# Selective scan beside an FP4 feed-forward: C by chunk parity, GpSimd products over two channel blocks, 28 weighed states in place of 20

**Profile.** The page is one execution under the profiler, slowest core; times in us unless marked ns, Lnnn a source line. Parts: engine busy times, 40 slices in busy tenths (PEclk is TensorE's granted clock), DMA queues, the critical chain, the costliest instruction groups (busy, mean ns, idle before and its releaser), DMA issues.

```text
span 5684.8 us, 79958 instructions
## 1 busy us (share of the span) xinstructions
PE 4886.1 (86%) x21764; PEld 3186.2 (56%) x21764; DVE 4871.6 (86%) x6055; ACT 2821.3 (50%) x4591; POOL 3984.9 (70%) x3130
## 2 busy tenths in 40 slices
PE   1799999999998788888888888888888888888867
PEld 1588888888886344444444444444444444444444
DVE  6676676676674399999999999999999999999998
ACT  1111111111111576666666666666667666667654
POOL 4333333333332499899999889989999998989996
PEclk9999999999999899999999999999999999999978
DMA  2111111111112222222232222322223232322221
GB/s 76 32 43 41 41 44 41 41 44 41 41 43 66 65 87 87 92 85 91 83 104 82 87 86 81 109 77 90 86 88 103 78 94 84 99 86 85 80 79 61
DMA packets 273645, 415.04 MB, mean 73 GB/s; under 512 B 31824, under 2 KB 105552, under 8 KB 269152
## 3 DMA queue, kind: packets, MB, share of 16 engines
q1 hardware_dynamic: 273248, 410.62, 22.8%
HBM read 340.23 MB, written 70.29 MB: 72 GB/s over the span
## 4 chain that ended last, share of the span: by engine, by line
DVE 23%; issue 18%; POOL 11%; PE 7%; ACT 7%; DVEq 1%; DMA 0%; POOLq 0%; ACTq 0%; SPq 0%
DVE hs L1159 14%; POOL v L963 8%; DVE acc L1173 8%; ACT decay L1117 3%; PE mm L1275 2%; PE ht L1288 2%; PE mm L1227 1%; DVEq L823 1%; POOL dt L989 1%; POOL sz L985 1%; ACT L1042 1%; POOL hw L971 1%; ACT xc L1042 1%; DVE rtb L1144 1%; PE mm L1244 1%
## 5 line engine op out<-in xcount | busy, mean ns | idle before, releaser
L963 POOL TENSOR_TENSOR v<-u,b_rep 128x512 f32<-128x512 f32 x2048 | 2555.2, 1274 | 201.9 <-DVE hs L1159 188.0
L1117 ACT ACTIVATE decay<-dt,a_neg 128x512 f32<-128x512 f32 x2048 | 1399.5, 688 | 1061.0 <-DVE hs L1159 1033.6
L1288 PEld LDWEIGHTS ht<-ident,hs 128*128 128x128 f32 x6912 | 827.8, 146 | 1503.4 <-issue 629.3
L1288 PE MATMUL ht<-ident,hs 128*128 128x128 f32 x6912 | 1127.5, 288 | 500.8 <-DVE acc L1173 318.6
L1159 DVE TENSOR_TENSOR_SCAN hs<-decay,v 128x512 f32<-128x512 f32 x1024 | 1232.3, 1216 | 152.3 <-POOL v L963 108.4
L1159 DVE TENSOR_TENSOR_SCAN hs<-decay,carry,v 128x512 f32<-128x512 f32 x1024 | 1293.3, 1275 | 26.7 <-ACT decay L1117 17.5
L1173 DVE SCALAR_TENSOR_TENSOR acc<-ht,c_now,acc 128x512 f32<-128x512 f32 x1728 | 1262.1, 730 | 11.9 <-PE ht L1288 11.4
L490 ACT ACTIVATE sg<-gate 128x512 f32<-128x512 f32 (+1 forms) x192 | 108.0, 563 | 1331.7 <-PE up L536 1331.7
L1275 PE MATMUL mm<-w_out,yt 128*128 128x512 f32 x1024 | 517.2, 612 | 43.5 <-ACT xb L1027 26.4
L1227 PE MATMUL mm<-x_in,w_in 128*128 128x512 f32 x1024 | 534.6, 634 | 21.3 <-DMA x_in<-xnt_d 17.8
L1244 PE MATMUL mm<-w_in,x_z 128*128 128x512 f32 x1024 | 507.0, 603 | 0.0
(11 more groups left out here) (126 smaller groups left out, 7655.0 us busy)
## 6 DMA issues: line engine op xcount, KB each, us to landing
b_rep<-ssm_d SPq DMA_DIRECT2D x512, 256.0 KB, 3.4
tap_diag<-tap_d SPq DMA_DIRECT2D x128, 256.0 KB, 3.3
w_out<-in_L_attn_W_out SPq DMA_DIRECT2D x32, 1024.0 KB, 6.9
rtb<-res_d SPq DMA_DIRECT2D x128, 256.0 KB, 4.2
c_rep<-ssm_d SPq DMA_DIRECT2D x320, 64.0 KB, 3.2
xt<-in_L_attn_x SPq DMA_DIRECT2D x64, 256.0 KB, 2.8
xnt_d<-xntb SPq DMA_DIRECT2D x64, 256.0 KB, 2.7
rt<-in_L_attn_x SPq DMA_DIRECT2D x64, 256.0 KB, 2.6
```

Of the source, the lines that this page charges most:

```text
L963: nc.gpsimd.tensor_tensor(v[k % 2][:, j, :], u[g][:, j, :], b_rep[k % 4][:, :], ALU.mult).then_inc(v_ready, 1)
L1117: nc.scalar.activation(decay[n % 3][:, :], dt[g][:, j, :], ACT.Exp, scale=a_neg[:, GD * g + j, s:s + 1]).then_inc(decay_ready, 1)
L1288: last = nc.tensor.transpose(ht[add_no[k, t] % 2][:, j, :], h[k % 2][:, j, t * P:(t + 1) * P], ident[:, :])
```

**Timings so far.**

| what | before |
| --- | --- |
| median of 3 runs | 5687.29 us (5685.86 to 5698.21) |
| profiled execution | 5686.64 us, span 5684.8 us |
| busy over the span | PE 86%, VectorE 86%, ScalarE 50%, GpSimd 70% |
| scans done in the stretch 2500 to 5500 us | 808 + 837 (128 to a chunk) |
| copies of C on VectorE in that stretch | 13, 33.9 us |
| VectorE's longest wait by kind in that stretch | ScalarE's decay, 35.4 us in 32 waits |

**Reference program.**

```python
xz = x @ W_in;  x_branch, z = jnp.split(xz, 2, axis=-1)          # D_INNER = 1024 channels
xc = silu(conv(x_branch) + conv_b)
ssm = xc @ W_x                                                   # B, C (16 states each) and dt
dt = softplus(ssm[..., -1:] + dt_bias);  A = -exp(A_log)
def step(h, inp):
    xt, dtt, Bt, Ct = inp
    h = h * exp(dtt[:, :, None] * A[None]) + (dtt * xt)[:, :, None] * Bt[:, None, :]
    return h, jnp.einsum('bds,bs->bd', h, Ct)
y = (scan(step) + xc * D_param) * silu(z)
out = y @ W_out
```

**Change tried.** C has two buffers by chunk parity, and ScalarE writes the one for the next chunk straight from PSUM; the copy on VectorE and its semaphore are gone. GpSimd's plain products (`drive`, and the three kinds of `extra`) take two channel or token blocks in one instruction of 128 x 1024, each with one semaphore increment of 2. Eight more states are weighed: 0, 1, 7, 11, 20, 21, 28 and 31.

```diff
-    WEIGHED = (2, 3, 4, 6, 8, 10, 12, 13, 14, 15, 16, 17, 18, 19, 22, 23, 24, 25, 26, 30)
+    WEIGHED = (0, 1, 2, 3, 4, 6, 7, 8, 10, 11, 12, 13, 14, 15, 16, 17, 18, 19, 20, 21, 22, 23, 24, 25, 26, 28, 30, 31)
...
-    c_now, c_next = sb("c_now", [P, NT, NS]), sb("c_next", [P, NT, NS])
+    c_now = [sb(f"c_now{p}", [P, NT, NS]) for p in range(2)]
...
-    POOL_AT = {2: [("y2", 1, 0), ("y2", 1, 1)], 3: [("y2", 1, 2), ("y2", 1, 3)], 7: [("sp", 1, 0), ("du", 1, 0)],
-               9: [("sp", 1, 1), ("du", 1, 1)], 11: [("sp", 1, 2), ("du", 1, 2)], 13: [("sp", 1, 3), ("du", 1, 3)],
-               22: [("y2", 0, 0), ("y2", 0, 1)], 23: [("y2", 0, 2), ("y2", 0, 3)], 29: [("sp", 0, 0), ("du", 0, 0)],
-               30: [("sp", 0, 1), ("du", 0, 1)], 31: [("sp", 0, 2), ("du", 0, 2), ("sp", 0, 3), ("du", 0, 3)]}
+    POOL_AT = {3: [("y2", 1, 0)], 4: [("y2", 1, 1)], 7: [("sp", 1, 0), ("du", 1, 0)],
+               11: [("sp", 1, 1), ("du", 1, 1)], 22: [("y2", 0, 0)], 23: [("y2", 0, 1)],
+               29: [("sp", 0, 0), ("du", 0, 0)], 31: [("sp", 0, 1), ("du", 0, 1)]}
...
-            for j in range(GD):
+            for j in range(0, GD, 2):
...
                 if k % NS == 0:
-                    wait(pool, u_ready, c.at(8, 4 * g + j + 1))
-                wait(pool, scanned, c.at(128, 4 * (k - 2) + j + 1))
-                nc.gpsimd.tensor_tensor(v[k % 2][:, j, :], u[g][:, j, :], b_rep[k % 4][:, :], ALU.mult).then_inc(v_ready, 1)
+                    wait(pool, u_ready, c.at(8, 4 * g + j + 2))
+                wait(pool, scanned, c.at(128, 4 * (k - 2) + j + 2))
+                nc.gpsimd.tensor_tensor(v[k % 2][:, j:j + 2, :], u[g][:, j:j + 2, :],
+                                        b_rep[k % 4][:, :].unsqueeze(1).broadcast_to([P, 2, CL]),
+                                        ALU.mult).then_inc(v_ready, 2)
...
-                wait(pool, z_ready, o.at(4, 2 * g + j // 2 + 1))
-                if j == LT:
+                wait(pool, z_ready, o.at(4, 2 * g + half + 1))
+                wait(pool, summed, sums(o, NS * g + NS - 1, j + 1))
+                if half == LT // 2:
                     wait(pool, yw_added, o.at(2, g + 1))
-                else:
-                    wait(pool, summed, sums(o, NS * g + NS - 1, j))
-                nc.gpsimd.tensor_tensor(sz[:, j, :], acc[g][:, j, :], sz[:, j, :], ALU.mult).then_inc(y2_ready, 1)
+                nc.gpsimd.tensor_tensor(sz[:, two, :], acc[g][:, two, :], sz[:, two, :], ALU.mult).then_inc(y2_ready, 2)
...
-                    wait(act, c_set, o.at(1, 0))
+                    wait(act, summed, o.at(ADDS, -ADDS))
                     wait(act, ct_done, o.at(1, 1))
-                    nc.scalar.activation(c_next[:, :, :], mm[bank_of("ct")][:, 0:NT * NS].rearrange("p (t s) -> p t s", t=NT),
+                    nc.scalar.activation(c_now[o.r % 2][:, :, :], mm[bank_of("ct")][:, 0:NT * NS].rearrange("p (t s) -> p t s", t=NT),
                                          ACT.Copy).then_inc(ct_copied, 1)
...
-                if n == LAG - 1 and c.exists(NC):
-                    wait(dve, summed, c.at(ADDS, 0))
-                    wait(dve, ct_copied, c.at(1, 1))
-                    nc.vector.tensor_copy(c_now[:, :, :], c_next[:, :, :]).then_inc(c_set, 1)
```

More of the change, by code:

```diff
@@ L716, in phase_b @@
     ssm_done, ssm_copied, ssm_stored, dt_rep_loaded = (sem(s) for s in ("ssm_done", "ssm_copied", "ssm_stored", "dt_rep_loaded"))
-    ct_done, ct_copied, c_set = sem("ct_done"), sem("ct_copied"), sem("c_set")
+    ct_done, ct_copied = sem("ct_done"), sem("ct_copied")
     sp_ops, relu_set, dt_ready, u_ready = sem("sp_ops"), sem("relu_set"), sem("dt_ready"), sem("u_ready")
@@ L973, in weigh, with extra @@
                                     ALU.mult).then_inc(weighed, 1)
-        def extra(c, what, g, j):
+        def extra(c, what, g, half):
             o = whose(c, what, g)
@@ L978, in extra @@
                 return
+            j = 2 * half
+            two = slice(j, j + 2)
             if what == "y2":
-                wait(pool, z_ready, o.at(4, 2 * g + j // 2 + 1))
-                if j == LT:
+                wait(pool, z_ready, o.at(4, 2 * g + half + 1))
+                wait(pool, summed, sums(o, NS * g + NS - 1, j + 1))
+                if half == LT // 2:
                     wait(pool, yw_added, o.at(2, g + 1))
-                else:
-                    wait(pool, summed, sums(o, NS * g + NS - 1, j))
-                nc.gpsimd.tensor_tensor(sz[:, j, :], acc[g][:, j, :], sz[:, j, :], ALU.mult).then_inc(y2_ready, 1)
+                nc.gpsimd.tensor_tensor(sz[:, two, :], acc[g][:, two, :], sz[:, two, :], ALU.mult).then_inc(y2_ready, 2)
             elif what == "sp":
-                wait(pool, sp_ops, o.at(16, 8 * g + 7 + j // 2))
-                wait(pool, relu_set, o.at(8, 4 * g + j + 1))
-                nc.gpsimd.tensor_tensor(dt[g][:, j, :], dt[g][:, j, :], u[g][:, j, :], ALU.add).then_inc(dt_ready, 1)
-            else:
-                wait(pool, xc_ready, o.at(ND, GD * g + j + 1))
-                wait(pool, dt_ready, o.at(8, 4 * g + j + 1))
-                nc.gpsimd.tensor_tensor(u[g][:, j, :], dt[g][:, j, :], xc[:, GD * g + j, :], ALU.mult).then_inc(u_ready, 1)
+                wait(pool, sp_ops, o.at(16, 8 * g + 7 + half))
+                wait(pool, relu_set, o.at(8, 4 * g + j + 2))
+                nc.gpsimd.tensor_tensor(dt[g][:, two, :], dt[g][:, two, :], u[g][:, two, :], ALU.add).then_inc(dt_ready, 2)
+            else:
+                wait(pool, xc_ready, o.at(ND, GD * g + j + 2))
+                wait(pool, dt_ready, o.at(8, 4 * g + j + 2))
+                nc.gpsimd.tensor_tensor(u[g][:, two, :], dt[g][:, two, :], xc[:, GD * g + j:GD * g + j + 2, :],
+                                        ALU.mult).then_inc(u_ready, 2)
         def part(c):
@@ L1168, in add_state @@
                 if g == 0 and t == 0:
-                    wait(dve, c_set, c.at(1, 1))
+                    wait(dve, ct_copied, c.at(1, 1))
             else:
@@ L1173, in add_state @@
             nc.vector.scalar_tensor_tensor(out=acc[g][:, t, :], in0=ht[add_no[k, t] % 2][:, :, :].rearrange("p j d -> p (j d)"),
-                                           scalar=c_now[:, t, s:s + 1], in1=acc[g][:, t, :],
+                                           scalar=c_now[c.r % 2][:, t, s:s + 1], in1=acc[g][:, t, :],
                                            op0=ALU.mult, op1=ALU.add).then_inc(summed, 1)
```

**Outcome.** New time over old: 0.9848, so faster.

The changed kernel took 5604.31 us (median of 4 runs, 5601.0 to 5604.82) against 5689.15 us for the kernel before in the same comparison: ratio 0.9848, 95% interval 0.9832 to 0.9863, 85 us less. The profiled execution took 5601.0 us, its span is 5599.2 us.

A forecast was written before the change was run, and what follows sets the result against it. The prediction took VectorE, busy 225.6 of 230 us, to set the state-space stage's pace, with GpSimd staying off the path. It summed 5687 - 125 + 10 = 5572 us, range 5540 to 5625 us.

The forecast's parts named there:

- What leaves VectorE: State-space stage, each of 16 chunks: eight adds (5.2 us) and the copy of C (2.6 us) go, 7.8 us a chunk, 125 us.
- the price of a pair: GpSimd's double-width product: about 2.15 us by another product's column step, 2.55 us if pairing saves nothing.
- stay wholly off the path: GpSimd, at 199 us a chunk, would stay below VectorE's new pace of some 225 us and not set the time.
- The way to the other side: Pairing saves nothing, GpSimd at 229 us a chunk plus waits paces: about 5,780 us; chance of slower by over 0.2%: 0.06.
- GpSimd's present waits: GpSimd's waits on scans, about 14 us a chunk, added unchanged to its work if it became the pacing engine.
- the term for what comes back: About 10 us lost again: decays and turned states that VectorE meets earlier, and the coarser pairs of v.

**Why the prediction was right in direction, and 30 us too hopeful.**

The main cause, outright: VectorE sets the pace of the state-space stage, and the change takes 7.7 us of its work out of each chunk of 233.5 us: the copy of C and eight adds. The kernel with C in two buffers and nothing else changed took 5646.9 us against 5690.0, 43 us less. With 20 states weighed and not 28, the rest of the change in place, it took 5648.3 us, so the eight weighings give the other 43 to 44 us. The measured total is 85 us (5689.2 to 5604.3).

*What leaves VectorE was sized right.* The prediction put it at 7.8 us a chunk, 125 us over 16: eight adds at 0.65 us, the distance from an add to the next scan, and 2.6 us for the copy. The trace shows 226.8 us of VectorE work a chunk before and 219.2 us after, 7.7 us or 123 us over 16. The adds' own duration, 0.72 us each, would have given some 0.6 us a chunk too much. The sum is closer than its terms: C in two buffers alone took 2.8 us of work a chunk and not 2.6, the eight weighings, set against 20 weighed states, 4.8 and not 5.2, and that these two misses cancel is luck.

*The copy was not work but a wait, and the prediction did not see it.* It held VectorE for 2.62 us in the median, but 15 of 16 copies ended within 0.06 us after a GpSimd product had ended. With GpSimd's products paired and the copy left in, the copy came while GpSimd paused and took 0.20 us, and the kernel took 5664.3 us, 26 us less than before. By the Trainium skill, page "SBUF — State Buffer", section "Who interferes with whom", a VectorE copy can run in a mode that takes the port pair it shares with GpSimd, and whoever comes second is blocked for the whole instruction of the first. The trace agrees that the copy is held, but it was held longer than one instruction: the copy of 3.76 us outlasted three GpSimd products that began with it or after it. For the sum it made no difference whether the 2.6 us were work or a wait. But the gains overlap: pairing alone took 26 us off, C in two buffers alone 43, and both together, with 20 states weighed, 42.

*The pairing is what makes the weighing pay, but not by what was forecast.* The prediction took a pair at about 2.15 us from the step between 512 and 1408 columns of another helper's products; it takes 2.36 us. GpSimd so has 76 x 2.36 + 28 x 1.27 = 215 us a chunk and not 199 us. The step that failed here is the price of a pair: a step between shapes was carried over from an instruction with another base: 1063 ns at 512 columns there, 1274 ns here. By the Trainium skill, page "GPSIMD Engine Reference", section "3.1 Elementwise — side-by-side cycle accounting", a two-input product costs about 2.6 cycles an element, which at the page's 1.2 GHz is an estimate of 2.2 ns; the step measured here is (2362 - 1274) / 512 = 2.1 ns, so the trace agrees. Nor did GpSimd stay wholly off the path: with each weighing cut to a quarter of its columns the kernel lay 99 us below the kernel before, 14 us more than the whole change.

*The way to the other side was drawn too dark.* The prediction held that the kernel would come to about 5,780 us if pairing saved nothing (its own terms, 229 us of work and 14 us of waits a chunk against 233.5 us, would give some 5,840 us). With the 28 weighed states, C in two buffers and no pairing it took 5643.6 us. GpSimd then ran with almost no pause, its idle time ahead of v falling from 165.6 to 53.2 us in 3,000 us, while VectorE waited 11.0 us a chunk. The new waits took back 4.4 of the 4.7 us a chunk that the adds freed: against the copy's removal alone the eight weighings gained 3 us, no more than the runs spread. The step that failed was to carry GpSimd's present waits (14 us a chunk) over to a state in which it would be the one waited for: an engine that waits for another because it runs ahead gives up these waits first.

*The step that failed in the sum was the term for what comes back: 10 us forecast, some 37 us measured.* VectorE's waits rose from 6.7 to 8.7 us a chunk (32 us over 16), the stage's first scan started 4.6 us later, and the tail was 1.2 us longer. The prediction named decays, turned states and the coarser pairs. The decays did wait more, 4.1 us a chunk and not 2.9. The pairs cost some 2 us once, at the start: from the end of the first chunk's last silu of xc to the first scan it took 33.3 to 33.8 us in the five kernels with pairs and 30.8 to 31.3 us in the three without. Within the chunks they are not guilty: with pairs and 20 weighed states the waits were 6.3 us a chunk. Nor did the turned states wait more in sum: their share fell from 1.9 to 1.0 us. The waits come with the eight weighings, which raise them by 2.4 us, half of the 4.8 us a chunk that they take off in work. With a weighing cut to a quarter of its columns, which relieves GpSimd of 23 us a chunk, 1.4 of the 2.4 us were still there (7.7 us of waits, kernel 99 us below before where the whole change is 85 below). So the larger part is not GpSimd's. The waits' rows put it on ScalarE and TensorE, whose pieces stand at fixed slots that VectorE now reaches sooner. One such place is identified: the two blocks of 4.6 us in which ScalarE loads a table, forms silu(z) and loads the table back. With a plain copy in place of silu(z) the decay's waits fell from 4.1 to 2.0 us a chunk and the kernel lay 109 us below before. Only one of these two places is new, 0.65 us a chunk; the other, 1.3 us, was there before.

The largest rise at one place lies ahead of the add of a closing product and the scan behind it (n = 42 and 43 of the chunk's 128 scans): 2.6 us a chunk after the change, 1.7 us with pairs and 20 states weighed, 1.8 us before. The row of the scan names ScalarE's decay, but ScalarE itself had sat idle for 6.04 us until a TensorE product was done:

```profile
3142.54 0.60 PE L1261 MATMUL mm<-ident,xs 128*128 128x128 f32 x4
3143.24 0.72 ACT L1073 ACTIVATE xs<-xc,dpar 128x512 f32<-128x512 f32 x1 [6.04 <-PE mm L1261]
3144.64 1.28 DVE L1162 TENSOR_TENSOR_SCAN hs<-decay,carry,v 128x512 f32<-128x512 f32 x1 [1.64 <-ACT decay L1120]
```

What stays open: how the rest of the new waits (adds behind turned states, decays near three newly weighed states) divides between ScalarE and TensorE. This, and the place just shown, were read from the traces only and not tried apart. At the first scan of a chunk the waits rose from 0.6 to 1.7 us a chunk; some 0.5 us of that came already with C in two buffers alone, all of it at the turn of the loop.

**What to carry to other kernels.**

When an engine at 98% busy loses work, ask at each place where that work stood which engine it meets there next; here half of what eight adds freed came back as waits, the larger part of them on engines that had looked free on average (ScalarE 66%, TensorE 86% busy in the 230 us window). Work added to a nearly full helper engine has to be paid for first: eight weighings were worth 43 us with GpSimd's products paired, and without the pairs 3 us, which lies inside the spread of the runs. A tiny instruction that takes far longer than its size, as 3.76 us for 64 columns here, can be a wait, and a look at what the neighbouring engine does at its end tells for what.

**What the runs showed of the hardware.**

- A VectorE copy of 128 x 64 float32 took 0.17 to 3.76 us. It took 0.20 us where GpSimd paused. Before the change 15 of 16 copies ended some 0.05 us after a GpSimd product had ended, and the longest were held through three products that began with them or after, not only to the end of the one that was running.
- In this stage GpSimd's float32 product of two inputs took 458 ns at 128 columns, 1274 ns at 512 and 2362 ns at 1024: 2.1 ns a column and about 0.19 us for each instruction, which is all that pairing saves.
- At the turn of the loop (every second chunk) the next record of VectorE's sequencer behind the taken branch came 5.2 to 5.7 us later after the change and 3.7 to 4.6 us later before it, while VectorE worked off what it had queued; at the loop's last, untaken branch it came 0.1 us later. The profile books the idle time in front of that scan (2.8 to 3.2 us after the change) mostly to GpSimd's v or to issue. With the copy's removal alone the distance was already 5.2 to 5.6 us; why it grew is open, and at five turns it is worth some 7 us at most.
